# Split logits, one buffer of probabilities, and one reduction each for the softmax's maximum and sum

### What is the reference?

```python
a = pooled @ attn_w.T + attn_b            # pooled: 2 x 2 means, 648 logits per token
a = a.reshape(B, h*w, heads, kk, kk).transpose(0, 2, 1, 3, 4) * scale
a = softmax(a, axis=-1)                   # over the nine of a window, 8 heads
v = einsum('blpi,poi->blpo', unfold(gn(x)), Wp)
o = einsum('bnlpq,bnlqd->bnlpd', a, v)    # the combination
y = fold(o) @ proj_w.T + proj_b
out = x + y
```

### What does the change do?

The logits' weights and the pooled values are each split into a high and a low float32r part, and three products of parts stand for each float32 product. The probabilities in SBUF have one buffer, and they are loaded one step of the queue later than before, after the combination that reads the old ones. The maximum and the sum over nine are one `tensor_reduce` each. The second tile of the statistics stage lies in `vtok`'s memory, and loading it waits for the split of the conv weights.

```diff
-SM = 12
+SM = 6
...
-        wa = sb("wa", [P, 2, NA])
+        wah = sb("wah", [P, 2, NA], F32R)
+        wal = sb("wal", [P, 2, NA], F32R)
...
-        vtok = sb("vtok", [P, 3, Q, C])
-        agvg = sb("agvg", [P, 2 * NG * (C + GR * PF)])
+        vtokx = sb("vtok", [P, STAT_W * C])
+        agvg = sb("agvg", [P, NG * (2 * C + GR * PF)])
...
-        half = sb("half", [P, 4, NF])
-        quart = sb("quart", [P, 2, NF])
         one = sb("one", [P, 3, NF])
...
-        pooled = sb("pooled", [P, 2, 2, P])
+        ph = sb("ph", [P, 2, 2, P], F32R)
+        pl = sb("pl", [P, 2, 2, P], F32R)
+        pooled = sb("pooled", [P, 2, P])
...
+        vtok = vtokx[:, 0:3 * Q * C].rearrange("p (k q c) -> p k q c", k=3, q=Q)
+        xt = [a[:, 0:STAT_W * C].rearrange("p (w c) -> p w c", c=C) for a in (agvg, vtokx)]
...
+                    elif k == 1:
+                        sp.wait_ge(s_wh, 1)
+                        sp.wait_ge(s_wl, 1)
...
                 for a in range(2):
+                    if a == 1:
+
+                        wait(sp, s_as, lin(t, 16, -32))
                     src = x_rows[bass.ds(lin(t, 2), 2), a * P:(a + 1) * P, :].rearrange("h w c -> w h c")
                     sp.dma_start(xraw[:, k, a], src).then_inc(s_xl[k], 16)
...
             def load_probs(t):
-                k = ring(t, 2)
-
-                if isinstance(t, int):
-                    wait(sp, s_c, 4 * (t - 1))
-                wait(sp, s_as, lin(t, 16, 16))
+
+                wait(sp, s_c, lin(t, 4))
                 for n in range(GT + 1):
                     lo, hi = max(0, 2 * n - 2), min(GR, 2 * n + 1)
                     at = ring(t, 3) * SCR + n * NA + (lo - (2 * n - 2)) * PF
                     src = bass.AP(scr.tensor, at, [[NF, Q], [GT * NA, NG], [1, (hi - lo) * PF]])
-                    dst = ag[Q * n:Q * (n + 1), k, :, lo:hi].rearrange("p g r f -> p g (r f)")
-                    sp.dma_start(dst, src).then_inc(s_ag[k], 16)
+                    dst = ag[Q * n:Q * (n + 1), :, lo:hi].rearrange("p g r f -> p g (r f)")
+                    sp.dma_start(dst, src).then_inc(s_ag, 16)
...
                     store_probs(t + 2)
                 if present(t + 1):
                     move_v(sp, t + 1, 0, NG // 2)
+                    load_probs(t + 1)
                 if present(t + 5) and not (isinstance(t, int) and t + 5 < 2):
                     load_x(t + 5)
-                if present(t + 2):
-                    load_probs(t + 2)
+                elif present(t + 2):
+                    wait(sp, s_as, lin(t, 16, 48))
...
             def logits(t):
                 k = ring(t, 2)
-                wait(pe, s_pu, lin(t, 1, 1))
+                wait(pe, s_pl, lin(t, 1, 1))
                 wait(pe, s_sm, lin(t, SM, 1 - SM))
                 for n in range(2):
-                    for a in range(2):
-                        last = nc.tensor.matmul(psl[:, n, 0:NA // 2], pooled[:, k, a],
-                                                wa[:, a, n * (NA // 2):(n + 1) * (NA // 2)],
-                                                start=(a == 0), stop=(a == 1))
+                    terms = [(p_part, w_part, a) for a in range(2)
+                             for p_part, w_part in ((pl, wah), (ph, wal), (ph, wah))]
+                    for m, (p_part, w_part, a) in enumerate(terms):
+                        last = nc.tensor.matmul(psl[:, n, 0:NA // 2], p_part[:, k, a],
+                                                w_part[:, a, n * (NA // 2):(n + 1) * (NA // 2)],
+                                                start=(m == 0), stop=(m == len(terms) - 1))
                 last.then_inc(s_l, 1)
...
-                    wait(pe, s_ag[k], pairs(t, AD, AD))
+                    wait(pe, s_ag, lin(t, AD, AD))
...
                 wait(act, s_um, lin(t, 1, 1))
                 wait(act, s_l, lin(t, 1, -1))
+                wait(act, s_pl, lin(t, 1))
                 for a in range(2):
-                    last = nc.scalar.activation(pooled[:, k, a], psx[:, a * P:(a + 1) * P], ACT.Identity,
+                    last = nc.scalar.activation(pooled[:, a], psx[:, a * P:(a + 1) * P], ACT.Identity,
                                                 scale=pscale[:, b, a:a + 1], bias=pbias[:, b, a:a + 1])
                 last.then_inc(s_pu, 1)
+                wait(act, s_pu, lin(t, 1, 1))
+                nc.scalar.activation(ph[:, k], pooled[:], ACT.Copy).then_inc(s_ph, 1)
...
+            def pooled_lo(t):
+                k = ring(t, 2)
+                wait(dve, s_ph, lin(t, 1, 1))
+                nc.vector.tensor_tensor(pl[:, k], pooled[:], ph[:, k].bitcast(F32), ALU.subtract).then_inc(s_pl, 1)
...
                 dve.wait_ge(s_sm, lin(t, SM, 1))
-                nc.vector.tensor_tensor(half[:], lg[:, 0:4], lg[:, 4:8], ALU.max).then_inc(s_sm, 1)
+                nc.vector.tensor_reduce(one[:, 0], lg.rearrange("p q f -> p f q"), AX.X, ALU.max).then_inc(s_sm, 1)
                 dve.wait_ge(s_sm, lin(t, SM, 2))
-                nc.vector.tensor_tensor(quart[:], half[:, 0:2], half[:, 2:4], ALU.max).then_inc(s_sm, 1)
-                dve.wait_ge(s_sm, lin(t, SM, 3))
-                nc.vector.tensor_tensor(one[:, 0], quart[:, 0], quart[:, 1], ALU.max).then_inc(s_sm, 1)
-                dve.wait_ge(s_sm, lin(t, SM, 4))
-                nc.vector.tensor_tensor(one[:, 1], one[:, 0], lg[:, 8], ALU.max).then_inc(s_sm, 1)
-                dve.wait_ge(s_sm, lin(t, SM, 5))
-                nc.vector.tensor_tensor(lg, lg, over_q(one[:, 1]), ALU.subtract).then_inc(s_sm, 1)
+                nc.vector.tensor_tensor(lg, lg, over_q(one[:, 0]), ALU.subtract).then_inc(s_sm, 1)
             def softmax_out(t):
                 k = ring(t, 2)
                 e = tl[:, k].rearrange("p (q f) -> p q f", q=Q)
                 wait(dve, s_exp, lin(t, 1, 1))
-                nc.vector.tensor_tensor(half[:], e[:, 0:4], e[:, 4:8], ALU.add).then_inc(s_sm, 1)
-                dve.wait_ge(s_sm, lin(t, SM, 7))
-                nc.vector.tensor_tensor(quart[:], half[:, 0:2], half[:, 2:4], ALU.add).then_inc(s_sm, 1)
-                dve.wait_ge(s_sm, lin(t, SM, 8))
-                nc.vector.tensor_tensor(one[:, 0], quart[:, 0], quart[:, 1], ALU.add).then_inc(s_sm, 1)
-                dve.wait_ge(s_sm, lin(t, SM, 9))
-                nc.vector.tensor_tensor(one[:, 1], one[:, 0], e[:, 8], ALU.add).then_inc(s_sm, 1)
-                dve.wait_ge(s_sm, lin(t, SM, 10))
+                nc.vector.tensor_reduce(one[:, 1], e.rearrange("p q f -> p f q"), AX.X, ALU.add).then_inc(s_sm, 1)
+                dve.wait_ge(s_sm, lin(t, SM, 4))
                 nc.vector.reciprocal(one[:, 2], one[:, 1]).then_inc(s_sm, 1)
-                dve.wait_ge(s_sm, lin(t, SM, 11))
+                dve.wait_ge(s_sm, lin(t, SM, 5))
                 nc.vector.tensor_tensor(e, e, over_q(one[:, 2]), ALU.mult).then_inc(s_sm, 1)
...
                     res_add(t + -1, 1)
+                if present(t + 4):
+                    pooled_lo(t + 4)
                 if present(t + 3):
                     softmax_out(t + 3)
```

More of the change, by code:

```diff
@@ L9 @@
 ACT = mybir.ActivationFunctionType
+AX = mybir.AxisListType
 B, H, W, C = 2, 256, 256, 256
@@ L32 @@
 KJ_AT = (1, 2, 0)
-W_DMAS = 6
+W_DMAS = 5
 ZEROED = 7
@@ L134, in build @@
         res = sb("res", [P, 2, 2, 2 * C])
-        pooled = sb("pooled", [P, 2, 2, P])
+        ph = sb("ph", [P, 2, 2, P], F32R)
+        pl = sb("pl", [P, 2, 2, P], F32R)
+        pooled = sb("pooled", [P, 2, P])
         y3 = sb("y3", [P, 2, 2, 3, YR])
         vg = agvg[:, 0:2 * NG * C].rearrange("p (k g c) -> p k g c", k=2, g=NG)
-        ag = agvg[:, 2 * NG * C:].rearrange("p (k g r f) -> p k g r f", k=2, g=NG, r=GR)
-        xt = [agvg[:, k * STAT_W * C:(k + 1) * STAT_W * C].rearrange("p (w c) -> p w c", c=C) for k in range(2)]
-        wvt = vtok[:].rearrange("p k q c -> p (k q c)")[:, 0:2 * Q * C].rearrange(
+        ag = agvg[:, 2 * NG * C:].rearrange("p (g r f) -> p g r f", g=NG, r=GR)
+        vtok = vtokx[:, 0:3 * Q * C].rearrange("p (k q c) -> p k q c", k=3, q=Q)
+        xt = [a[:, 0:STAT_W * C].rearrange("p (w c) -> p w c", c=C) for a in (agvg, vtokx)]
+        wvt = vtokx[:, 0:2 * Q * C].rearrange(
             "p (a i j c) -> p a i j c", a=2, i=3, j=3)
-        avgm = half[:].rearrange("p q f -> p (q f)")[:, 0:P]
+        wat = y3[:].rearrange("p k a j r -> p (k a j r)")[:, 0:2 * NA].rearrange("p (a f) -> p a f", a=2)
+        avgm = one[:].rearrange("p q f -> p (q f)")[:, 0:P]
         slabf = slab[:].rearrange("p k e f -> p (k e f)")
@@ L168, in build @@
         s_wl = sem("s_conv_weights_lo")
+        s_w3 = sem("s_logit_weights")
+        s_wah = sem("s_logit_weights_hi")
+        s_wal = sem("s_logit_weights_lo")
         s_zero = sem("s_zeroed")
@@ L190, in build @@
         s_pu = sem("s_pooled_evacuated")
+        s_ph = sem("s_pooled_hi")
+        s_pl = sem("s_pooled_lo")
         s_l = sem("s_logits")
@@ L194, in build @@
         s_as = sem("s_probs_stored")
```

(19 more changed lines are left out.)

### What does the profiler show before the change?

One profiled execution on the slowest core, in us unless ns is written; L12 is line 12 of the kernel. 1 busy time (PEld: TensorE's weight loads), 2 busy tenths in 40 slices (PEclk: granted clock), 3 DMA queues, 4 the chain that ended last, 5 costly groups with the idle time before them and its releaser, 6 DMA issues.

```text
span 4827.5 us, 149590 instructions
## 1 busy us (share of the span) xinstructions
PE 4295.0 (89%) x56848; PEld 3586.0 (74%) x56848; DVE 4199.2 (87%) x6996; ACT 1629.6 (34%) x3334; POOL 2392.1 (50%) x1807
## 2 busy tenths in 40 slices
PE   0001999999999999999999999999999999999998
PEld 0001788888888888888888888888888888888886
DVE  7988788888888998888898888889888888888995
ACT  0000333333333333333333333333333333333332
POOL 0001455555555555555555555555555555555553
PEclk9999999999999999999999999999999999999999
DMA  9794888888888888888888888888888888888885
GB/s 362 304 356 180 231 245 240 241 241 240 243 241 234 243 240 240 241 244 238 242 240 242 237 240 243 237 240 242 240 242 236 241 240 241 240 246 235 242 241 170
DMA packets 1000848, 1180.41 MB, mean 245 GB/s; under 512 B 416580, under 2 KB 863944, under 8 KB 995784
## 3 DMA queue, kind: packets, MB, share of 16 engines
q1 hardware_dynamic: 715400, 607.59, 42.1%
q0 software_dynamic: 110656, 402.70, 25.4%
q10 hardware_dynamic: 174080, 160.50, 14.5%
HBM read 627.02 MB, written 220.18 MB: 175 GB/s over the span
## 4 chain that ended last, share of the span: by engine, by line
PE 77%; DVE 13%; DMA 5%; issue 4%; ACT 1%; DVEq 0%; SPq 0%; ACTq 0%; POOL 0%
PE psv L426 30%; PE psc L468 19%; PE psp L479 16%; PE psl L452 10%; DMA agvg<-in_x 4%; DVE xl L662 3%; DVE y L713 2%; DVE res L612 2%; PE psx L488 1%; DVE slab L612 1%; DVE tl L681 1%; DVE tl L670 1%; DVE res L721 1%; DVE slab L619 1%; ACT vtok L558 0%
## 5 line engine op out<-in xcount | busy, mean ns | idle before, releaser
L426 PE MATMUL psv<-wvh,xl 128*128 128x256 f32 (+1 forms) x3072 | 1158.5, 377 | 24.8 <-ACT vtok L558 23.3
L468 PE MATMUL psc<-agvg 126*32 126x78 f32 x40960 | 1115.0, 252 | 37.0 <-issue 20.1
L468 PEld LDWEIGHTS psc<-agvg 126*32 126x32 f32 x40960 | 987.8, 112 | 193.9 <-issue 117.1
L369 POOL TENSOR_TENSOR res<-res,pb 128x1024 f32<-128x1024 f32 (+1 forms) x256 | 637.9, 2492 | 879.8 <-DVE res L721 871.1
L426 PE MATMUL psv<-wvh,xh 128*128 128x256 f32 (+1 forms) x3072 | 1037.3, 338 | 0.0
L426 PE MATMUL psv<-wvl,xh 128*128 128x256 f32 (+1 forms) x3072 | 1037.0, 338 | 0.0
L479 PE MATMUL psp<-wp,y 128*128 128x256 f32 x4096 | 995.0, 386 | 4.2 <-DVE res L721 4.0
L662 DVE TENSOR_TENSOR xl<-xraw,xh 128x1024 fp32r<-128x1024 f32 x256 | 937.2, 3661 | 4.5 <-ACT xh L547 4.5
L479 PEld LDWEIGHTS psp<-wp,y 128*128 128x128 f32 x4096 | 737.1, 189 | 130.4 <-issue 48.9
L362 POOL DMA_DIRECT2D res<-in_x x254 | 183.5, 722 | 1027.9 <-DMA out_y<-res 1004.5
L426 PEld LDWEIGHTS psv<-wvh,xl 128*128 128x128 f32 x3072 | 579.7, 189 | 147.8 <-ACT vtok L558 67.2
(11 more groups left out here) (70 smaller groups left out, 4433.7 us busy)
## 6 DMA issues: line engine op xcount, KB each, us to landing
agvg<-in_x SPq DMA_DIRECT2D x32, 4096.0 KB, 12.7
slab<-in_x POOLq DMA_DIRECT2D x256, 512.0 KB, 6.7
xraw<-in_x SPq DMA_DIRECT2D x512, 256.0 KB, 5.5
res<-in_x POOLq DMA_DIRECT2D x254, 512.0 KB, 7.1
out_y<-res POOLq DMA_DIRECT2D x254, 512.0 KB
agvg<-vtok ACTq DMA_DIRECT2D x1024, 126.0 KB
agvg<-vtok SPq DMA_DIRECT2D x1024, 126.0 KB
scr_probs<-tl SPq DMA_DIRECT2D x256, 324.0 KB
```

The costliest lines, as they stand in the source:

```text
L369: nc.gpsimd.tensor_tensor(tile, tile, pb[:].unsqueeze(1).unsqueeze(1).broadcast_to([P, 2, n, C]), ALU.add).then_inc(s_rb, 1)
L426: last = nc.tensor.matmul(psv[:, bank, at * C:(at + n) * C], x_part[:, k, 2 * a + row, first:first + P], w_part[:, a, ki, kj].rearrange("p ...
L468: last = nc.tensor.matmul(psc[part, s % 2, n // 4, 3 * GR * (g - g0):3 * GR * (g - g0 + 1)], vg[0:KP, k, g, n * HD:(n + 1) * HD], probs[:, n],
```

### How fast was the old version?

| what | value |
|---|---|
| time, median of 3 runs | 4828.46 us (4826.88 to 4834.06) |
| the profiled execution's own time | 4829.09 us |
| its span | 4827.5 us |
| busy in the span: TensorE matmul, weight load | 4295.0 us (89%), 3586.0 us (74%) |
| VectorE, ScalarE, GpSimd | 4199.2 us (87%), 1629.6 us (34%), 2392.1 us (50%) |
| TensorE in 40 slices of 120.7 us | 0 in the first three, 0.1 in the fourth, then 0.9 |
| VectorE's statistics L612, L619: busy | 369.1 us |
| DMA share in the steady part (40 slices) | 0.8 |
| maximum tree L673, L675, L677, L679: busy | 119.9 + 80.1 + 59.6 + 61.7 us |
| sum tree L687, L689, L691, L693: busy | 308.8 + 420.6 + 60.2 + 59.7 us |
| x loads L268, issue to landing | 5.5 us (median) |
| chain that ended last | PE 77%, DVE 13%, DMA 5%, issue 4%, ACT 1% |

### Did it help?

Slower: a run takes 5.0% more time than it did.

The kernel after takes 5072.13 us (median of four runs, 5065.53 to 5084.84), against 4829.28 us before: 1.0505 times as long, 95% interval 1.0479 to 1.053. The profiled execution's span is 5063.8 us.

A forecast was written before the change was run, and what follows sets the result against it. TensorE was taken to set the pace, busy 16.8 us of a 17.1 us step. From 4827.5 us, shorter logits save 55 us (0.2 us a step) and 5 us is added for short waits and prologue: 4778 us, range 4745 to 4930.

The forecast's parts named there:

- the slack of the late load: SyncE's queue: load issue behind the moves of v ends at 2025.6, next combination at 2027.5, leaving 1.9 us for landing.
- an earlier softmax: Softmax, and with it the store, was to come about 1.5 us earlier than before, adding room for the load's landing.
- The step without waits: Steady part of the kernel: one step put at about 17.1 us, TensorE busy for 16.8 us of it.
- this way to slower: Loads land 5.5 us after issue like x's, TensorE waits about 1 us a step: about 5020 us; slower 0.30.
- The saving on the logits: TensorE's logits: twelve split products at 1.8 us replace four f32 products at 2.02 us; 0.2 us a step, 55 us.
- The reductions: VectorE: eight tree instructions, 4.6 us with waits for GpSimd, become two reductions over 648 elements, about 0.83 us each.
- this relief: VectorE's shorter work from reductions replacing trees: most of it was said to be slack already and to buy nothing.

### Why was the prediction wrong?

The prediction said 4778 us, faster, with 4745 to 4930 us as its range. The kernel took 5072.13 us, 243 us more than before.

**The main cause** is the place that the single buffer gives to the load of the probabilities: late in SyncE's stream, behind the moves of v, with the next combination waiting for it. Two kernels with two buffers, which differ in the place of the load and in waits of SyncE only, took 4781.58 us (load early) and 4991.32 us (load late): 210 us. Both multiply by the high part of the logits' weights where the change has the low part, with the same number and size of products. With the buffer's part of the change alone the kernel took 5065.75 us, so the loss is there in full without the rest of the change. With SyncE's moves of v left out and the single buffer kept it took 4755.39 us (one run, which also moves less data). That the only buffer was still being read held the loads up for 16.1 us in all: it is the moves ahead of them that make them late. The loss shows as idle time at the combination's matmuls, 295.6 us against 37.0 us before. 119.8 us of it are named as waits for the loads and 160.3 us as "issue", gaps in which TensorE mostly waited for its instructions, by the timing of the instruction packets.

**The step that failed** was the slack of the late load. The prediction set the end of its issue against the next combination, found 1.9 us left for landing, hoped for 1.5 us more from an earlier softmax, and called it "little but possibly enough"; the landing itself got no size in its sum. The combinations that had to wait started 2.95 us after the last issue on average. The room was smaller, too. Where the prediction had the moves start 2.0 us after a combination, less the hoped 1.5 us, they start 1.07 us after it in the kernel whose loads are early, against 2.08 us before: 1.0 us came. More could not, as behind the softmax they wait for the last evacuation of v (149 times in the some 168 steps of the whole change between 1000 and 4000 us). Issuing the moves takes 6.96 us and not 6.54 us, issuing the loads 6.94 us and not 6.66 us, with 0.18 us between. The step without waits is 16.74 us and not 17.1 us: it was 16.92 us before, and the shorter logits also shorten the time in which the load may land. By these means 1.6 us were left where 2.95 us were needed.

What the prediction took for one step is a loop over two. A combination delays the next step's moves only by way of TensorE's work and the evacuation of v, 18.22 us in the step read in the trace; from those moves to the combination that they feed it takes 5.91 us (moves), 8.41 us (loads), 3.13 us (landing) and 0.12 us between, 17.57 us. That is 17.9 us a step, and the mean step took 17.87 us against 16.92 us before.

The prediction named this way to slower, about 1 us of waiting in a step and 5020 us, and gave it a chance of 0.30. The mechanism was right, and with the 5.5 us that loads of x needed to land against 1.9 us of slack it was the likelier case by the prediction's own numbers: 3.6 us short, or 2.1 us with the earlier softmax, and not 1 us. That 5020 us came near is partly luck. The landing took 2.95 and not 5.5 us, the waits named for the loads are 119.8 us in all, 0.47 us a step, and the gaps put down to "issue" and the lower clock, which the prediction did not have, make up the rest.

The Trainium skill (Perfetto Trace Analysis, What "DMA-bound" means) counts a sequencer full of DMA slices among the limits of a kernel, beside the DMA engines. The trace agrees in part: the chain went over to SyncE's queue (25%), while the DMA engines' share fell from about 0.84 to 0.80 in the steady part. But SyncE issues for 15.4 us of each step of 17.87 us (6.96 moves, 6.94 loads, 1.09 x, 0.41 store), which is 86%, and it was 86% before as well, 14.5 of 16.92 us. So it is not how full the queue is that changed, but what waits for its end. The Trainium skill (DMA: Bandwidth & Descriptors, Issuing engines are not separate DMA queues) calls the sequencer's time to start a DMA "usually small relative to the DMA itself". For a single load the trace agrees, a median of 0.33 us of issue. Fourteen in a row take 6.94 us, more than the 2.95 us from the last issue to the release of TensorE.

**The saving on the logits** was right as to sign and about right as to size. 0.2 us a step was forecast, and 2.02 us became 1.74 us, 0.28 us a step. With two buffers and the load in its early place, and the rest of the change kept but for the low part of the weights, a step was 0.17 us shorter than before (16.74 against 16.92 us) and the kernel 43 us faster, where 55 us had been forecast for the logits alone.

**The reductions** were mis-sized. One was put at 0.83 us from a subtraction of 648 elements; the two take 1.39 and 1.44 us, 1.7 times as long. VectorE's softmax still shrank (its two trees of pairwise maxima and sums took 4.57 us a step before, with their waits for GpSimd, against 2.83 us for the two reductions). That this relief buys nothing is not shown by a run of its own. Putting trees and float32 logits back under the late load left the time where it was (5065.75 against 5072.13 us), but there a later start of the moves (1.41 against 0.49 us after the combination's start) and a shorter issue of the loads (6.14 against 6.94 us) set each other off.

**The clock** was not in the prediction, and it is part of the price of idle time. These are windows of 2 us of the kernel after (length, TensorE busy, granted clock, DMA share, GB/s), and its combinations around them:

```profile
2122.00:2124.00 2.00, 1.37 (x6) 1.00 0.53 132
2124.00:2126.00 2.00, 0.00 (x0) 1.00 0.97 260
2126.00:2128.00 2.00, 1.91 (x62) 0.56 1.00 292
2128.00:2130.00 2.00, 2.00 (x76) 0.59 1.02 304
2130.00:2132.00 2.00, 2.00 (x46) 1.00 0.83 270
```

```profile
2126.09 5.09 PE L484 MATMUL psc<-agvg 126*32 126x78 f32 x160 [2.72 <-DMA agvg<-scr_probs]
...
2143.07 4.43 PE L484 MATMUL psc<-agvg 126*32 126x78 f32 x160
```

TensorE stood idle from about 2123.4 to 2126.09, waiting for the probabilities; then the granted clock fell to 0.56 and 0.59 for about 4 us, that is to 1.2 GHz for most of that time, and the 160 matmul records of this combination took 5.09 us where those of the next took 4.43 us. The kernel before has 5 stretches at 1.2 GHz, the kernel after 33. The mean granted clock fell from 0.997 to 0.986; were TensorE busy in all the slow stretches, that would be (0.997 - 0.986) x 5064 = 56 us at most. The Trainium skill (TensorE: Matmul & The Clock Gate, HAM oscillation) describes this: a wait for a DMA makes the work behind it start at the low clock. The trace agrees here: 2.7 us of waiting for the probabilities, then 0.56 and 0.59.

**What stays open** is why TensorE waits for instructions more often when the load is late, and why SyncE's moves take 6.96 us in the whole change and 6.18 us with the same late load into two buffers. The second kernel took 81 us less.

### What carries over to other kernels?

When a second buffer is given up, don't ask only whether the one buffer is free in time, but write down the loop that the late load closes: what releases the first issue ahead of it on its queue, every issue from there to the last load, the landing, and the reader's work until that release comes again. Then divide by the number of steps that the loop spans and compare with the length of a step. Here that was 18.22 + 17.57 us over two steps, against 16.74 us a step without the waits. An issuing queue is a serial engine: what stands ahead of the critical load in it counts in full, and moving a part of it to an engine that computes costs that engine the same time (the kernel that gave half of the loads to ScalarE took 5342.43 us). A landing for which there is no number is a term of the sum all the same. A saving on another engine shows only once that loop is shorter than the engine's own work.

### What did the hardware show unexpectedly?

- TensorE can run out of instructions in the middle of a combination. In the kernel after it has 68 gaps of over 1 us that no semaphore ended, 134.1 us in all, and 61 of them ended 1.2 to 1.65 us after a 16 KB packet on the queue of the kind "instruction"; with the loads early there are 17 such gaps.
- The time to issue a DMA is not fixed. SyncE's five moves of v take 6.13 to 6.96 us on average in the six kernels where ScalarE issues five for most of the same time, and 4.46 us in the kernel with the loads ahead of them, where ScalarE's are over. The loads' place differs there too, so that ScalarE is the cause is likely but not shown alone.
- A reduction over nine with a stride of 72 elements takes 1.39 us for 648 elements, where the subtraction of 648 elements takes 0.84 us. Whether the operation or the stride does it, no run here shows.
- The reduction of the sum hardly waits for GpSimd, whose work overlaps it in nearly every step. It takes 1441 ns on average, 51 ns more than the maximum's, which is mostly not overlapped. In the tree before, an addition of 144 elements, likewise overlapped, took 1643 ns on average where the maximum of 144 took 313 ns.
